# A recommendation tower on one core: the Gram by single samples in four 32-column tiles, without evictions, and eleven tables held in SBUF

## The edit

The Gram takes one sample per matmul: 32 stationary and 27 moving columns, four samples in the four 32-column tiles of the array. A sample's features stand packed at 27 columns, so that the 32 stationary columns run into the next sample's first five. Each tile of samples has a PSUM bank of its own, and VectorE's transpose reads it there; `copy_gram` and `zg` are gone. Eleven tables are held (fields 12 and 15 join), in all units. The order of the work on the engines is laid out anew.

```diff
-HOT = (2, 3, 6, 8, 9, 22, 23, 24, 25)
+HOT = (2, 3, 6, 8, 9, 12, 15, 22, 23, 24, 25)
...
-LEAN = (3, 5, 7)
...
     def looked(u):
-        return range(1 if u in LEAN else 0, NH)
+        return range(NH)
...
-        xT = sb("xT", [P, 2, P, ROWS])
+        xT_all = sb("xT", [P, 2, P * FEATS + ROWS - FEATS])
+        xT = xT_all[:, :, 0:P * FEATS].rearrange("d a (s f) -> d a s f", f=FEATS)
...
-        zg = [sb(f"zg{a}", [P, FEATS, ROWS]) for a in range(2)]
...
         h1 = sb("h1", [P, 2, UNIT])
-        h2 = sb("h2", [P, M2, UNIT])
+        h2 = h1
...
-        g_ps = [ps(f"g_ps{i}", [P, GROUPS, PITCH]) for i in range(2)]
+        g_ps = [ps(f"g_ps{i}", [P, P // GROUP, ROWS]) for i in range(2)]
...
             def gram(t, c):
...
-                if n >= 2:
-                    pe.wait_ge(out_act, n - 1)
-                    pe.wait_ge(out_dve, dve_chunks(*divmod(n - 2, CHUNKS)))
-                for i in range(GROUPS):
-                    s0 = GROUP * (GROUPS * c + i)
-                    for two in range(2):
-                        pair = xT[:, t % 2, s0 + 2 * two:s0 + 2 * two + 2, :]
-                        last = pe.matmul(g_ps[c % 2][2 * ROWS * two:2 * ROWS * two + TALL, i, 0:WIDE],
-                                         pair.rearrange("d s f -> d (s f)")[:, 0:TALL],
-                                         pair[:, :, 0:FEATS], start=True, stop=True)
+                    if t >= 2:
+                        pe.wait_ge(z_turned, t - 1)
+                for i in range(GROUPS * c, GROUPS * (c + 1)):
+                    for j in range(GROUP):
+                        s0 = FEATS * (GROUP * i + j)
+                        last = pe.matmul(g_ps[t % 2][ROWS * j:ROWS * (j + 1), i, 0:FEATS],
+                                         xT_all[:, t % 2, s0:s0 + ROWS], xT_all[:, t % 2, s0:s0 + FEATS],
+                                         start=True, stop=True)
                 last.then_inc(gram_done, 1)
...
-            def copy_gram(t, c):
-                if t == 0 and c == 0:
-                    dve.wait_ge(zg_zero, 1)
-                dve.wait_ge(gram_done, CHUNKS * t + c + 1)
-                for j in dve_parts(t, c):
-                    last = dve.tensor_copy(*gram_out(t, j, c))
-                last.then_inc(out_dve, 1)
...
             def pack(t):
-                dve.wait_ge(out_act, CHUNKS * (t + 1))
-                dve.wait_ge(out_dve, dve_chunks(t, CHUNKS - 1))
-                dve.transpose(zf[:].rearrange("p (f g) -> p g f", g=FEATS), zg[t % 2][:]).then_inc(z_turned, 1)
+                dve.wait_ge(gram_done, CHUNKS * (t + 1))
+                dve.transpose(zf[:].rearrange("p (f g) -> p g f", g=FEATS),
+                              g_ps[t % 2][:, :, 0:FEATS].rearrange("p n g -> p g n")).then_inc(z_turned, 1)
...
-            def copy_gram(t, c):
...
-                for j in range(GROUP - len(dve_parts(t, c))):
-                    last = act.copy(*gram_out(t, j, c))
-                last.then_inc(out_act, 1)
```

More of the change, by code:

```diff
@@ L58, in dlrm_tower @@
     LAYERS = M1 + M2 + 1
-    FIELDS = COLD + HOT[0:1]
     def looked(u):
-        return range(1 if u in LEAN else 0, NH)
+        return range(NH)
     def pairs(u):
@@ L102, in dlrm_tower @@
     GROUPS = P // GROUP // CHUNKS
-    PITCH = P
-    WIDE = 2 * FEATS
-    TALL = ROWS + FEATS
     PQ = -(-PAIR_ROWS // P)
@@ L133, in sem @@
             return ctx.enter_context(nc.semaphore(name))
-        idx = sb("idx", [P, TILES, NC + 1], I32)
+        idx = sb("idx", [P, TILES, NC], I32)
         hot_idx = sb("hot_idx", [P, LISTS, UNIT], I32)
@@ L140, in dlrm_tower @@
         dT = sb("dT", [P, UNIT])
-        emb = sb("emb", [P, 2, NC + 1, D])
-        xT = sb("xT", [P, 2, P, ROWS])
+        emb = sb("emb", [P, 2, NC, D])
+        xT_all = sb("xT", [P, 2, P * FEATS + ROWS - FEATS])
+        xT = xT_all[:, :, 0:P * FEATS].rearrange("d a (s f) -> d a s f", f=FEATS)
         with nc.sbuf_tensor("stage", [P, NH, HOT_ROWS * D], F32) as stage:
@@ L196, in dlrm_tower @@
         pads_zero = sem("pads_zero")
-        zg_zero = sem("zg_zero")
         wd_summed = sem("wd_summed")
@@ L209, in dlrm_tower @@
         gram_done = sem("gram_done")
-        out_act = sem("out_act")
-        out_dve = sem("out_dve")
         z_turned = sem("z_turned")
@@ L232, in weight_chunk @@
             return w2_high[:, i - K1, :], w2_low[:, i - K1, :], w2s[:, i - K1, :]
[L234 to L246, removed]
         def hidden_place(u, i):
@@ L252, in hidden_place @@
             if i < M1:
-                return g_ps[i // 2][:, 4 * (i % 2):4 * (i % 2) + 2, :].rearrange("m a s -> m (a s)")
+                return g_ps[i // 2][:, 16 * (i % 2):16 * (i % 2) + 8, :].rearrange("m a s -> m (a s)")
             return (l_ps[:, 0, :], rows_ps[:, 0:UNIT])[i - M1]
@@ L325, in _ @@
                       allow_small_or_imprecise_dtypes=True).then_inc(rows_numbered, 1)
-            for a in range(2):
-                last = pool.memset(xT[:, a, :, FEATS:ROWS], 0.0)
-            last.then_inc(pads_zero, 1)
+            pool.memset(xT_all[:, :, P * FEATS:], 0.0).then_inc(pads_zero, 1)
             def keep_pace(t, n):
@@ L337, in keep_pace @@
                 elif m % 2 == 0:
[L339 to L342, removed]
+                    k = m // 2
+                    if 0 < k <= 2 * CHUNKS:
+                        pool.wait_ge(gram_done, 2 * CHUNKS * (u - 1) + (min(k, CHUNKS) if u == 1 else k))
+                    elif k:
                         pool.wait_ge(looked_up, lookups(u) + min(k - 2 * CHUNKS, len(looked(u))))
@@ L353, in _ @@
                         pool.indirect_dma_start(
-                            emb[:, t % 2, n, :], None, tables[FIELDS[n]][:, :],
+                            emb[:, t % 2, n, :], None, tables[COLD[n]][:, :],
                             bass.IndirectOffsetOnAxis(ap=idx[:, t, n:n + 1], axis=0)
@@ L400, in gram @@
             def gram(t, c):
-                n = CHUNKS * t + c
                 if c == 0:
@@ L499, in last_layers @@
                 layer(UNITS - 2, M1)
-                pe.wait_ge(out_act, CHUNKS * TILES)
-                pe.wait_ge(out_dve, dve_chunks(TILES - 1, CHUNKS - 1))
                 pe.wait_ge(dense_cut, UNITS)
                 for i in range(M1):
+                    if i % 2 == 0:
+                        pe.wait_ge(z_turned, TILES - 1 + i // 2)
                     hidden_chunk(UNITS - 1, i, PQ, True, False)
@@ L506, in last_layers @@
                 layer(UNITS - 2, M1 + 1)
+                layer(UNITS - 2, M1 + M2)
                 pe.wait_ge(z_cut, TILES)
@@ L509, in last_layers @@
                 last_first_part(1)
-                layer(UNITS - 2, M1 + M2)
                 last_first_part(2)
@@ L531, in first_unit @@
                 turn(0, 4)
-                look_up(0, 8)
+                for i in range(8, NH):
+                    look_up(0, i)
                 gram(0, 0)
@@ L552, in _ @@
                 even, odd = 2 * u, 2 * u + 1
-                if u > 1:
-                    look_up(u, 0)
                 turn(even, 0)
-                if u > 1:
-                    look_up(u, 1)
-                turn(even, 1)
                 if u >= 2:
@@ L561, in _ @@
                 look_up(u, 2)
+                turn(even, 1)
+                look_up(u, 3)
                 turn_z(even - 1)
-                look_up(u, 3)
                 if u >= 2:
                     layer(u - 2, M1 + 1)
+                look_up(u, 4)
                 turn(even, 2)
-                look_up(u, 4)
                 look_up(u, 5)
@@ L585, in _ @@
                 layer(u - 1, 3)
+                gram(even, 2)
                 turn(odd, 3)
-                gram(even, 2)
+                gram(even, 3)
                 turn(odd, 4)
-                gram(even, 3)
                 gram(odd, 0)
+                if u + 1 < UNITS:
+                    look_up(u + 1, 0)
                 gram(odd, 1)
+                if u + 1 < UNITS:
+                    look_up(u + 1, 1)
                 gram(odd, 2)
@@ L664, in _ @@
             dve.tensor_copy(rows_ps[:, 0:HOT_ROWS], row_of[:]).then_inc(rows_ready, 1)
-            for a in range(2):
-                last = dve.memset(zg[a][:], 0.0)
-            last.then_inc(zg_zero, 1)
             dve.memset(zc[:, PAIR_ROWS:], 0.0)
@@ L677, in _ @@
             one_hot(1, 0)
-            for u in range(UNITS):
-                even, odd = 2 * u, 2 * u + 1
[L680 to L707, removed]
+            one_hot(1, 1)
+            dve.wait_ge(w1_landed, 64)
+            dve.tensor_tensor(wz[:, PQ, :], wz[:, PQ, :], wd2[:], ALU.add).then_inc(wd_summed, 1)
+            cut_dense(0)
+            one_hot(1, 2)
+            pack(0)
+            one_hot(1, 3)
+            cut_z(0)
+            for u in range(1, UNITS):
+                even, odd = 2 * u, 2 * u + 1
+                pack(even - 1)
+                one_hot(u, 4)
+                one_hot(u, 5)
+                cut_z(even - 1)
+                if u == 1:
```

(96 more changed lines are left out.)

## What the kernel has to compute

```python
e = stack([tbl_f[ids[:, f]] for f in range(26)], axis=1)          # 2048 x 26 x 128
combined = concatenate([dense[:, None, :], e], axis=1)            # 2048 x 27 x 128
interactions = einsum('bfd,bgd->bfg', combined, combined)         # a 27 x 27 Gram per sample
z = concatenate([dense, interactions[:, iu0, iu1]], axis=1)       # upper triangle: 351 pairs
h = concatenate([z, dense], axis=1)                               # 607
h = maximum(h @ W_top1 + b_top1, 0.0)                             # 512
h = maximum(h @ W_top2 + b_top2, 0.0)                             # 256
y = h @ W_top3
```

## Where the time went without the edit

| | |
|---|---|
| time, median of 3 runs | 382.63 us |
| profiled execution, its own time | 382.78 us |
| its span | 381.0 us |
| TensorE matmul busy | 335.5 us (88%) |
| VectorE busy | 268.5 us (70%) |
| GpSimd busy | 267.2 us (70%) |
| ScalarE busy | 190.7 us (50%) |
| mean granted TensorE clock | 0.967 |

### Its profile

How to read it: one execution, slowest core, us unless ns; L and a number is a source line. 1 busy time by engine, 2 the same in 40 slices (tenths; PEclk the granted TensorE clock), 3 DMA queues, 4 the chain that set the end, 5 groups by cost and what they waited for, 6 DMA issues and landing times.

```text
span 381.0 us, 9822 instructions
## 1 busy us (share of the span) xinstructions
PE 335.5 (88%) x4118; PEld 316.7 (83%) x4118; DVE 268.5 (70%) x275; ACT 190.7 (50%) x424; POOL 267.2 (70%) x287
## 2 busy tenths in 40 slices
PE   0997886897999989995999989996999989996796
PEld 0886775796899979985999979995899979995686
DVE  5699968979895788646696688738596698802451
ACT  1388546456532683454532674355533575345543
POOL 7777777777777777777777777777777777777000
PEclk9999899999999999998799999998899999999699
DMA  7974832353333333424233342423344342222000
GB/s 220 343 218 85 263 99 59 83 98 77 84 84 92 96 82 73 108 55 103 56 82 98 81 97 66 104 61 88 74 77 97 78 99 61 80 52 56 9 2 1
DMA packets 23012, 35.64 MB, mean 94 GB/s; under 512 B 6252, under 2 KB 16748, under 8 KB 22968
## 3 DMA queue, kind: packets, MB, share of 16 engines
q0 software_dynamic: 8896, 18.24, 20.0%
q1 hardware_dynamic: 13976, 16.77, 16.4%
q10 hardware_dynamic: 96, 0.00, 0.0%
HBM read 34.98 MB, written 0.01 MB: 92 GB/s over the span
## 4 chain that ended last, share of the span: by engine, by line
PE 53%; POOL 13%; DVE 11%; ACT 9%; issue 8%; DMA 4%; POOLq 0%; SPq 0%; DVEq 0%; ACTq 0%
PE l_ps L388 26%; POOL emb L353 13%; PE g_ps L419 9%; DVE onehot L607 6%; PE t_ps L397 4%; ACT zg L775 3%; PE h_ps L432 3%; DMA emb<-in_tbl,idx 3%; PE h_ps L434 3%; PE h_ps L433 3%; PE l_ps L380 3%; DVE zg L630 2%; PE t_ps L428 1%; DMA hot_idx<-in_hot_ids 1%; ACT hot_high L734 1%
## 5 line engine op out<-in xcount | busy, mean ns | idle before, releaser
L353 POOL DMA_INDIRECT emb<-in_tbl,idx x278 | 265.0, 953 | 84.9 <-issue 78.9
L607 DVE TENSOR_TENSOR onehot<-hot_idx,rows_ps 128x2048 fp32r<-128x2048 int32 x69 | 155.7, 2281 | 8.0 <-PE l_ps L380 3.4
L419 PEld LDWEIGHTS g_ps<-xT 128*59 128x59 f32 x2048 | 65.9, 145 | 18.9 <-issue 10.6
L419 PE MATMUL g_ps<-xT 128*59 128x54 f32 x2048 | 72.5, 230 | 10.0 <-ACT zg L775 4.5
L388 PE MATMUL l_ps<-onehot,hot_low 128*128 128x256 f32 x528 | 77.7, 290 | 3.5 <-DVE onehot L607 1.6
L388 PE MATMUL l_ps<-onehot,hot_high 128*128 128x256 f32 x528 | 74.8, 285 | 0.0
L388 PEld LDWEIGHTS l_ps<-onehot,hot_low 128*128 128x128 f32 x528 | 68.1, 192 | 5.4 <-ACT xT L755 2.4
L388 PEld LDWEIGHTS l_ps<-onehot,hot_high 128*128 128x128 f32 x528 | 68.8, 194 | 0.0
L764 ACT COPY xT<-t_ps 128x384 f32<-128x384 f32 (+1 forms) x80 | 47.4, 592 | 33.2 <-PE t_ps L397 32.8
L775 ACT COPY zg<-g_ps 27x216 f32<-27x216 f32 x160 | 52.6, 329 | 21.3 <-PE g_ps L419 16.6
L755 ACT COPY xT<-l_ps 128x512 f32<-128x512 f32 (+1 forms) x37 | 25.8, 697 | 72.5 <-PE l_ps L388 70.0
(11 more groups left out here) (64 smaller groups left out, 299.4 us busy)
## 6 DMA issues: line engine op xcount, KB each, us to landing
hot_idx<-in_hot_ids SPq DMA_DIRECT2D x69, 128.0 KB
stage<-in_hot_tables SPq DMA_DIRECT2D x9, 512.0 KB, 6.0
emb<-in_tbl,idx POOLq DMA_INDIRECT x278
dT<-in_dense_t SPq DMA_DIRECT2D x8, 128.0 KB
wz<-in_W_pairs SPq DMA_DIRECT2D x1, 512.0 KB
w2s<-in_W_top SPq DMA_DIRECT2D x1, 512.0 KB
wz<-in_W_dense SPq DMA_DIRECT2D x1, 256.0 KB
wd<-in_W_dense SPq DMA_DIRECT2D x1, 256.0 KB
```

What stands on the lines that cost most here:

```text
L353: pool.indirect_dma_start(emb[:, t % 2, n, :], None, tables[FIELDS[n]][:, :], bass.IndirectOffsetOnAxis(ap=idx[:, t, n:n + 1], axis=0)).th ...
L419: last = pe.matmul(g_ps[c % 2][2 * ROWS * two:2 * ROWS * two + TALL, i, 0:WIDE], pair.rearrange("d s f -> d (s f)")[:, 0:TALL], pair[:, :, ...
L607: dve.tensor_tensor(onehot[n % ONEHOTS][:], here, rows, ALU.is_equal).then_inc(onehot_ready, 1)
```

## A guess before measuring

With GpSimd relieved, TensorE was to set the pace: busy 335.5 + 38 (lookups) - 3 (transposes) - 33 (Gram) = 337 us, plus 32 us of gaps, gave 370 us, between 350 and 420 us.

## On the chip

The kernel now needs 6.1% more time.

The changed kernel takes 405.54 us (median; before, beside it, 382.87 us): slower by a factor of 1.0612, 95% interval 1.0583 to 1.0641. The forecast was 370 us, between 350 and 420, with faster as the likeliest outcome.

What follows compares the result with a forecast made beforehand.

Steps and rivals of the forecast that it cites:

- the likeliest outcome: Whole kernel: faster by over 2%, chance 0.52; within 2% had 0.15, slower by over 2% 0.33.
- GpSimd stops setting the pace: GpSimd: 38 fewer gathers at 1.24 us each move its end forward by 47 us, so TensorE must set the pace.
- The lookups' term: TensorE: 19 more lookups of about 2.0 us each add 38 us of busy time.
- The Gram's term: TensorE's Gram: 4096 records at 7 to 8 ns, about 30 us plus chunk ends, against 72.5 us: -33 us.
- the sum: Whole kernel: TensorE's busy time of 337 us plus 32 us of gaps, given as 370 us.
- The strongest way to the other side: Gram: fixed cost near 27 ns a record, 110 us in all, kernel near 440 us; slower by over 2% had 0.33.
- TensorE's gaps: TensorE's idle time: of 45.5 us about 17 go with gather and eviction waits, some 4 come back: 32 us.
- the longer first unit: First unit: two more tables there give some 4 us back to TensorE's gaps.
- the forecast 337: TensorE's busy time in us: 335.5, plus 38 for lookups, less 3 for transposes, less 33 for the Gram.

## Looking back

### Why the prediction was wrong

**The main cause.** The change puts two more tables on TensorE, which became the engine that sets the pace as soon as GpSimd was relieved. With the tables back at nine, and the new Gram, its packing and its order of work all kept, the kernel took 374.9 us: 30.7 us less than the changed kernel, and 2.1% under the kernel before. So the rest of the change is a small gain, and the two tables turn it into a loss of 6.1%. They cost in two places. Before the first Gram, 12.7 us: two more tables to load, split and look up, and a stop of TensorE of 6.65 us that they bring about. And 3.1 us in each of seven units: 45.8 us on TensorE, where with nine tables GpSimd's 34 gathers set 42.7 us.

**GpSimd stops setting the pace: right.** Its waits for the Gram went to 60.2 us and TensorE's for gathered rows vanished. But what this can bring is only the distance to the next engine. The forecast named TensorE as that engine, and then gave it time that it does not have.

**The lookups' term, 19 x 2.0 = 38 us: some 6 us short.** One lookup follows another in 1.92 us, 36 us for 19, but the busy time of all lookups went from 154.5 to 198.5 us, 44 us more: a lookup's last records are still ending when other work has begun, and a few lookups ran at half the granted clock.

**The Gram's term, -33 us: half of it came, and this is the first step that failed.** The forecast read the old record's price, 27 ns at the full granted clock and 45 ns at half of it, as column time, and expected half the columns and twice the tiles side by side to bring it to 7 to 8 ns, 30 us in all and a few us for the ends of the chunks. The busy time went from 72.5 to 56.3 us, 16 us less. The reading of the old record holds: from start to start the trace has 28 and 50 ns, so most of it goes with the clock. The new record is what was sized wrongly. In the best chunks it takes 9 ns, in others 12.5, for a reason that no run shows; the mean is 10.6 ns once the ends of the 64 chunks, 0.2 us each and so 13 us together, are taken off the 56.3. And it follows the columns only weakly: with 54 of them instead of 27 the Gram was busy for 63.5 us, and the kernel took 408.1 us, inside the spread of the changed kernel's own runs.

**What the sum had at nothing: the arrival of TensorE's instructions.** The new Gram has twice the records, each a weight load and a matmul. Stops in front of TensorE's matmuls for which the profile names no wait went from 3.2 to 10.8 us. With every Gram matmul done twice the time grew by 115 us, 28 ns for each added record; with as many records of the same shape spread between lookups it grew by 64 us, 15 ns each. The traces show why. Instructions come in packets of 256, enough for 128 records; with the Gram doubled all 48 stops inside it lie a multiple of 256 instructions apart, to within one, and each ends 1.1 to 1.6 us after such a packet landed. Where many records stand in a row, a packet comes every 3.6 us, 14 ns an instruction and 28 ns a record; what has arrived runs at 9 ns a record at best. Slower work between, such as a lookup (32 instructions in 1.92 us, 60 ns each), gives the packets time to come. Why a packet does not come sooner is not shown. That 28 ns is near the old record's 27 ns is chance: the old records follow each other evenly at 28 ns, with one stop of 0.8 us in all.

**The strongest way to the other side was half true.** It gave a record a fixed 27 ns and the kernel 440 us. Records added behind a Gram do cost 28 ns, but not the first 4096, most of which run on instructions that have already arrived.

**TensorE's gaps, 45.5 us to fall to 32: wrong, the second step that failed.** They came to 47.7 us. The waits for gathered rows and evictions went as forecast, and others took their place: the stops for instructions above, and waits for ScalarE's copies of looked-up rows, 16.1 us instead of 1.5. The longest of these was in plain sight in the diff: in the first unit ScalarE's copy of the dense features was put ahead of the third copy of looked-up rows, and their load comes behind that of all eleven tables. ScalarE stood still there for 7.57 us and TensorE for 6.65. With that copy alone moved later, the first Gram started at 46.0 instead of 53.0 us, and the kernel took 399.5 us, 6.05 us less. The forecast gave the longer first unit 4 us in all; it took 10.6.

The sum: busy time came out 21.5 us above the forecast 337, some 17 of it from the Gram, and the gaps 15.7 us above 32. That 405.5 us lies between 350 and 420 is owed to the width of the range; the likeliest outcome named, a gain, did not come.

The page "TensorE: Matmul & The Clock Gate" of the Trainium skill, section "Wait — 56ns, not 53.3ns?", says that matmuls never start closer together than about 25 ns, however small they are. Over four column tiles the trace does not bear that out for a burst: 64 records in 0.76 us are 9 ns each. In a long row an added record costs 28 ns, but that is not such a floor: between the stops the same records start 9 ns apart. The page's section "Part 3: Packing small matmuls — row/col tiling" gives about 4 ns between the starts of matmuls in different tiles; no chunk here is as fast.

### What to carry to other kernels

Before work is moved from one engine to another, find the time of a unit by each engine: here GpSimd's 34 gathers (42.7 us) against TensorE's 45.8 us with eleven tables. Only the difference down to the second engine can be won, and here two tables too many lost more than they relieved. Many small matmuls are priced by their instructions more than by their columns: put them between long ones rather than in a row, and price them by adding some of the same kind at the same place. When an engine stops where the program has no wait, count its instructions from stop to stop and look at the page's row of the instruction queue. In a start-up phase, look at each engine's queue for a copy that waits for the last of a row of loads while others stand ready behind it.

### What the hardware showed that was not expected

A matmul record of 32 by 27 columns in fp32 has three prices in this kernel: 9 ns in a burst behind lookups, 15 ns spread between lookups with all that goes with it, 28 ns in a long row behind a Gram. A record of 54 columns costs 12 ns in the same burst. TensorE stopped for up to 3.1 us at a time inside a chunk without any wait, 62.3 us in all with the Gram done twice, always at a multiple of 256 instructions from the stop before and until shortly after the next packet of 16 KB on the instruction queue had landed.
